# Splitting the attention weights inside the expert loop instead of in the token stage

## The chip, the cores and the metric

The kernel runs on one core of one Trainium2 chip. The metric is the device time of one execution in microseconds (us). All data are float32. A matrix product that must keep float32 accuracy is done with operands that are split into a high part (type float32r, written by a ScalarE copy) and a low part (the input minus the high part, a VectorE subtraction); three products, high times high, low times high and high times low, are summed in PSUM.

## The reference

x has 8 x 512 tokens of width 512. It is normalised without scale or shift, and the result goes through two branches that meet at the end:

```python
xn = _layernorm(x)
s = attention(xn, Wqkv_w, Wqkv_b, out_w, out_b)      # 16 heads of width 32
g = silu(moe(xn, router_w, e_bias, W_gate, W_up, W_down,
             shared_gate, shared_up, shared_down))   # 32 experts, 4 per token, capacity 160
return x + s * g
```

Each expert gathers at most 160 token rows, computes (silu(X W_gate) * (X W_up)) W_down with an inner width of 256, scales each row by its router weight and adds it to the token's row. A shared expert of inner width 512 is added for every token. Attention needs the weights qkv_wT (512 x 1536) and out_wT (512 x 512), together 4 MB.

## The kernel before, in words

The program has three phases, each a block with one hand-written instruction list per engine; engines meet only through semaphores, and all of them meet at the end of a phase.

**tokens_phase** loops over 8 batches of 512 tokens. Per batch TensorE (PE) does the gate and up products of the shared expert in four slices (gate_up(0) to gate_up(3)), transposes the next batch's normalised rows, does the router's logits and prefix counts, and the down product (down). ScalarE (ACT) and VectorE (DVE) make silu, the split parts and the routing; GpSimd (POOL) scatters 16 columns of slot numbers per batch into slot_table in DRAM. In every batch this phase also prepares 512 KB of the attention weights: SP loads them into wb_raw, ACT copies them to wb_h (L374), DVE subtracts to wb_l (L576, between place_tokens and hidden(1) in DVE's list), and SP stores both to DRAM as wb_hi and wb_lo (L245, L246).

**experts_phase** loops over 32 experts. SP's list is, per expert e: load_gu(e), which waits until gate_up(e-2) has freed its raw_gu buffer and issues the gate and up weights (L769, L770, 512 KB each); load_dn(e), which waits until the low part of the down weights of expert e-2 is made (L775); and for six values of e a call load_next(sp, part). There are two raw_gu and two raw_dn buffers. PE's list is gate_up(e+1), turn(e+2) (transposes of the gathered rows xs into tpe), down(e). ACT's list is split_dn(e+1) (dn_hi), silu(e+1), x_copy(e+2) (xt), hid_high(e+1) (he_hi), and the two scaled copies ys of expert e. DVE's list is dn_part(e) (dn_lo) and hidden(e) (hid_e, then he_lo). POOL gathers the rows of expert e+3 and scatters (adds) those of expert e to acc_rows.

load_next fills the attention phase's tiles: with expert 3 it loads all of w_hi (4 MB) from wb_hi, with experts 26 to 29 one quarter of w_lo (1 MB each) from wb_lo, with experts 28 and 29 the first batch's xT_hi and xT_lo (1 MB each), and with expert 30 the biases (qk_bias, v_bias, o_bias).

**attention_phase** uses w_hi, w_lo, xT_hi and xT_lo from SBUF; the change does not touch it.

Of the kernel before, what the change touches and what calls it, by code (L numbers as in the profile page):

```python
# [41 lines left out]

def tokens_phase(nc, consts, x, router_wT, e_bias, gateT, upT, downT, qkvT, outT,
                 xn_rows, acc_rows, table, wb_hi, wb_lo, xT):
    ident, = consts
    PICKS, WEIGHS, PLACES = 16, 6, 7
    KC = PICKS + WEIGHS + PLACES
# [1 line left out]
    with ExitStack() as ctx:  # L51
# [24 lines left out]
        sw_raw = sb("sw_raw", [P, KT, 2 * IS])  # L76
        sw_hi = sb("sw_hi", [P, KT, 3 * IS], F32R)
        sw_lo = sb("sw_lo", [P, KT, 3 * IS], F32R)
        wb_raw = sb("wb_raw", [P, 1024])
        wb_h = sb("wb_h", [P, 1024], F32R)  # L80
        wb_l = sb("wb_l", [P, 1024], F32R)

        xin = [sb(f"xin{i}", [P, TT, D]) for i in range(2)]
        xn = [sb(f"xn{i}", [P, TT, D]) for i in range(2)]
# [67 lines left out]
        bias_loaded = sem("a_bias_loaded")  # L152
        split_hi = sem("a_split_hi")
        split_lo = sem("a_split_lo")
        wb_loaded = sem("a_wb_loaded")
        wb_high = sem("a_wb_high")
        wb_split = sem("a_wb_split")
        pool_set = sem("a_pool_set")
        carried = sem("a_carried")
        wb_stored = sem("a_wb_stored")  # L160
        stat_step = sem("a_stat_step")
        var_ready = sem("a_var_ready")
        std_ready = sem("a_std_ready")
# [42 lines left out]
        @block.sync  # L206
        def _(sp):
            sp.dma_start(xin[0][:], x_v[0]).then_inc(x_loaded[0], 16)
            sp.dma_start(rw_raw[:], router_wT.rearrange("(k p) e -> p k e", p=P)).then_inc(rw_loaded, 16)
            for k in range(KT):  # L210
                for j, w in enumerate((gateT, upT)):
                    sp.dma_start(sw_raw[:, k, j * IS:(j + 1) * IS], w[k * P:(k + 1) * P, :]).then_inc(sw_loaded[k], 16)
            sp.dma_start(bias_row[:], e_bias.rearrange("(a e) -> a e", a=1).to_broadcast([P, E])
                         ).then_inc(bias_loaded, 16)
            sp.dma_start(xin[1][:], x_v[1]).then_inc(x_loaded[1], 16)
            for k in range(KT):
                sp.wait_ge(split_lo, k + 2)
                sp.dma_start(sw_raw[:, k, 0:IS], downT[k * P:(k + 1) * P, :]).then_inc(dn_loaded[k], 16)
            sp.wait_ge(ln_done, 1)
            sp.dma_start(xn_v[0], xn[0][:]).then_inc(xn_stored[0], 16)  # L220
            sp.wait_ge(xlo_done, 2)
            for part, xt in enumerate((xT_hi[0], xT_lo[0])):
                sp.dma_start(xT[0, part].rearrange("p (k s) -> p k s", k=KT), xt[:].bitcast(F32)
                             ).then_inc(xT_stored[0], 16)

            sp.wait_ge(consts_done, 10)

            def batch(n, i, u):
                c, d = u, 1 - u
# [4 lines left out]
                sp.wait_ge(wb_stored, 32 * n)
                if u == 0:
                    sp.dma_start(wb_raw[:], qkvT[bass.ts(i, P), 0:1024]).then_inc(wb_loaded, 32)
                else:
                    sp.dma_start(wb_raw[:, 0:512], qkvT[bass.ts(i, P), 1024:1536]).then_inc(wb_loaded, 16)
                    sp.dma_start(wb_raw[:, 512:1024], outT[bass.ts(i, P), :]).then_inc(wb_loaded, 16)
# [4 lines left out]
                sp.wait_ge(wb_split, n + 1)  # L244
                sp.dma_start(wb_hi[bass.ts(i, P), u * 1024:(u + 1) * 1024], wb_h[:].bitcast(F32)).then_inc(wb_stored, 16)  # L245
                sp.dma_start(wb_lo[bass.ts(i, P), u * 1024:(u + 1) * 1024], wb_l[:].bitcast(F32)).then_inc(wb_stored, 16)  # L246
# [11 lines left out]
            sp.wait_ge(wb_stored, 32 * B)  # L258
# [55 lines left out]
        def _(act):  # L314
# [40 lines left out]
            def batch(n, i, u):  # L355
# [17 lines left out]
                act.wait_ge(wb_loaded, 32 * n + 32)  # L373
                act.activation(wb_h[:], wb_raw[:], ACT.Copy).then_inc(wb_high, 1)  # L374
                silu(1)
                hid_high(1)
                if exists(n, 1):
# [22 lines left out]
        def _(dve):  # L400
# [155 lines left out]
            def batch(n, i, u):  # L556
# [15 lines left out]
                if exists(n, 1):  # L572
                    xlo(n + 1, d, 0)
                place_tokens(n)
                dve.wait_ge(wb_high, n + 1)
                dve.tensor_tensor(wb_l[:], wb_raw[:], wb_h[:].bitcast(F32), ALU.subtract).then_inc(wb_split, 1)  # L576
                hidden(1)
                hid_low(1)
                if exists(n, 1):
# [121 lines left out]
            over_batches(pe, batch)  # L701


def experts_phase(nc, consts, W_gate, W_up, W_down, xn_rows, acc_rows, table, load_next, wait_next):
    ident, = consts
    C2 = 2 * CAP
    NX = 3

    with ExitStack() as ctx:  # L709
# [55 lines left out]
        def _(sp):  # L765
# [55 lines left out]
        def _(act):  # L821
# [28 lines left out]
            for e in range(E):  # L850
# [6 lines left out]
                    hid_high(e + 1)  # L857
                if e >= 2:
                    act.wait_ge(scattered[e % 2], 32 * (e // 2))
                for h in range(2):  # L860
                    act.wait_ge(down_done, 2 * e + h + 1)
                    act.activation(ys[e % 2][:, h, :], yp[0:HALF, h, :], ACT.Copy, scale=shares[:, h, e:e + 1]  # L862
                                   ).then_inc(y_done, 1)

        @block.vector
        def _(dve):
# [730 lines left out]
def recurrent_moe_attention_kernel(nc: bass.Bass, x: bass.AP, qkv_wT: bass.AP, qkv_b: bass.AP, out_wT: bass.AP,  # L1597
# [9 lines left out]
    wb_hi = scratch("wb_hi", [D, 4 * D])  # L1607
    wb_lo = scratch("wb_lo", [D, 4 * D])
    xT = scratch("xT", [B, 2, P, KT * S])

    with ExitStack() as ctx:
        ident = ctx.enter_context(nc.sbuf_tensor("ident", [P, P], F32))
        tokens_phase(nc, (ident,), x, router_wT, e_bias, gateT, upT, downT, qkv_wT, out_wT,
                     xn_rows, acc_rows, table, wb_hi, wb_lo, xT)
# [10 lines left out]
        def load_next(sp, part):  # L1625

            def weights(tile, rows, k):
                sp.dma_start(tile[:, k, :].bitcast(F32), rows[k * P:(k + 1) * P, :]).then_inc(next_loaded, 16)

            if part == 0:  # L1630
                for k in range(KT):
                    weights(w_hi, wb_hi, k)
            elif part <= KT:
                weights(w_lo, wb_lo, part - 1)
            if part in (KT - 1, KT):
                tile = (xT_hi, xT_lo)[part - KT + 1]
                sp.dma_start(tile[:].bitcast(F32), xT[0, part - KT + 1].rearrange("p (k s) -> p k s", k=KT)
                             ).then_inc(next_loaded, 16)
# [49 lines left out]
```

## Time and profile before

| | |
|---|---|
| median of 3 runs | 1636.05 us (1633.42 to 1636.79) |
| the profiled execution | 1632.09 us, span 1630.4 us from its first to its last instruction |
| tokens phase | 0 to 345.5 us (then SP issues the slots load of the expert phase) |
| expert phase | 345.5 to about 665.7 us (then PE starts the attention phase) |
| attention phase | 665.7 us to the end |
| PE / PE weight loads / DVE / ACT / POOL busy | 90% / 72% / 63% / 58% / 60% of the span |
| mean granted TensorE clock | 0.964 |

The busy shares are averages over three phases with different limits, so they say little about a change that touches two of them; the rows further down are taken stage by stage. Times in rows are microseconds from the start of the span. "gup" is the PSUM tile of an expert's gate and up products, so its PE rows are gate_up(0) to gate_up(31) in order. An idle time in brackets is that of the engine just before the row, with what ended it. "SPq" rows are the issues of DMAs on SP's queue.

### The profile page before, as it was taken

Reading aid. Unit: us, or ns where it says so; the run is one execution under the profiler, and the core shown is the slowest. Engines: PE = TensorE matmul, PEld = TensorE weight load, DVE = VectorE, ACT = ScalarE, POOL = GpSimd, SP = SyncE. Lnnn points to the kernel's source line nnn. Section 1 sums busy time; section 2 is a strip of 40 time slices with the busy share of each in tenths; the row PEclk is TensorE's granted clock in tenths of the full one; section 3 lists DMA queues with packets and bytes.
Section 4 is the critical chain, followed back from the end, with each engine's and each line's share of the span. In section 5 each row is a group of like instructions: output and inputs, shape, how many; then the busy total and the mean of one; then the engine's idle time right before and its main releaser. Section 6 shows DMA issues by size and latency. Waiting matters only on the chain.

```text
span 1630.4 us, 23509 instructions
## 1 busy us (share of the span) xinstructions
PE 1471.1 (90%) x7572; PEld 1180.4 (72%) x7572; DVE 1026.1 (63%) x1682; ACT 938.1 (58%) x1281; POOL 980.1 (60%) x589
## 2 busy tenths in 40 slices
PE   4999999958999998488999999999999999999984
PEld 3788888847878877365877777777777777777753
DVE  6777777502222222158878788778788787887782
ACT  2444444313444444147877777777777777777773
POOL 1444444453555554247768777677687687776783
PEclk9999999979999999789999999999999999999987
DMA  8466665349989998325534625445455446254342
GB/s 292 132 216 219 221 219 189 142 137 309 262 246 247 258 312 261 55 49 120 118 73 108 159 56 152 103 93 152 81 127 130 77 113 158 51 150 109 77 130 65
DMA packets 109791, 251.40 MB, mean 154 GB/s; under 512 B 19968, under 2 KB 21024, under 8 KB 104352
## 3 DMA queue, kind: packets, MB, share of 16 engines
q1 hardware_dynamic: 90800, 220.11, 45.4%
q0 software_dynamic: 18928, 30.48, 9.8%
q8 instruction: 36, 0.59, 0.2%
q14 instruction: 27, 0.22, 0.0%
HBM read 129.37 MB, written 70.36 MB: 123 GB/s over the span
## 4 chain that ended last, share of the span: by engine, by line
PE 35%; DVE 8%; DMA 6%; issue 5%; ACT 3%; SPq 2%; POOL 1%; DVEq 0%; POOLq 0%; ACTq 0%
PE pv L1523 8%; PE aux L1473 7%; PE mx L1501 6%; PE sc L1512 5%; PE aux L1536 4%; PE aux L1483 4%; DMA k_stack<-k_lo 3%; DVE neg_max L1324 3%; ACT probs L1209 2%; DVE p_hi L1331 2%; SPq L1112 1%; DMA q_stack<-q_hi 1%; DVE ctx_sum L1337 1%; POOL p_lo L1439 1%; DVE norm L1343 1%
## 5 line engine op out<-in xcount | busy, mean ns | idle before, releaser
L1439 POOL TENSOR_TENSOR p_lo<-probs,p_hi 128x1024 fp32r<-128x1024 f32 x256 | 622.0, 2433 | 257.7 <-DVE p_hi L1331 178.2
L1324 DVE TENSOR_REDUCE neg_max<-mx 128x2 f32<-128x1024 f32 x256 | 311.2, 1216 | 36.5 <-PE mx L1501 35.7
L1209 ACT ACTIVATE probs<-sc 128x1024 f32<-128x1024 f32 x256 | 261.7, 1022 | 112.4 <-PE sc L1512 108.4
L1523 PE MATMUL pv<-p_hi,v_cols 128*96 128x512 f32 x512 | 205.4, 401 | 7.4 <-POOL p_lo L1439 7.3
L1523 PE MATMUL pv<-p_lo,v_cols 128*96 128x512 f32 x512 | 203.7, 398 | 0.0
L1501 PE MATMUL mx<-k_stack,q_stack 96*128 96x512 f32 x512 | 168.7, 412 | 38.6 <-DVE neg_max L1324 19.9
L1331 DVE CAST p_hi<-probs 128x1024 fp32r<-128x1024 f32 x144 | 131.1, 910 | 93.6 <-ACT probs L1209 86.4
L1512 PE MATMUL sc<-q_stack,k_stack 98*128 98x512 f32 x512 | 168.4, 410 | 10.6 <-ACT probs L1209 8.0
L807 POOL DMA_INDIRECT acc_rows<-ys,tokens x64 | 91.3, 1426 | 130.7 <-ACT ys L862 112.9
L305 POOL DMA_INDIRECT slot_table<-entry,slot_no x128 | 131.4, 1027 | 43.7 <-issue 43.7
L1501 PEld LDWEIGHTS mx<-k_stack,q_stack 96*128 96x128 f32 x512 | 95.2, 194 | 82.3 <-DVE neg_max L1324 32.3
L910 PEld LDWEIGHTS gup<-xt,raw_gu 128*128 128x128 f32 x1024 | 144.9, 199 | 8.3 <-DMA raw_gu<-in_W_up_dram 2.8
L910 PE MATMUL gup<-xt,raw_gu 128*128 128x160 f32 x1024 | 147.0, 303 | 3.6 <-ACT xt L830 1.8
L1215 ACT ACTIVATE p_hi<-probs 128x1024 fp32r<-128x1024 f32 x112 | 118.7, 1060 | 5.3 <-PE pv L1523 1.8
L1523 PEld LDWEIGHTS pv<-p_hi,v_cols 128*96 128x96 f32 x512 | 84.0, 164 | 43.5 <-POOL p_lo L1439 14.7
L1473 PE MATMUL aux<-xT_hi,w_hi 128*128 128x512 f32 x256 | 103.2, 403 | 13.4 <-PEq L709 12.7
L1523 PEld LDWEIGHTS pv<-p_lo,v_cols 128*96 128x96 f32 x512 | 84.4, 165 | 35.4 <-issue 0.3
L1512 PEld LDWEIGHTS sc<-q_stack,k_stack 98*128 98x128 f32 x512 | 86.6, 194 | 30.4 <-ACT probs L1209 12.3
L869 DVE TENSOR_TENSOR dn_lo<-raw_dn,dn_hi 128x1024 fp32r<-128x1024 f32 x32 | 39.3, 1228 | 109.0 <-ACT dn_hi L826 109.0
L653 PE MATMUL gu<-xT_hi,sw_hi 128*128 128x512 f32 x256 | 103.3, 403 | 0.0
L1473 PE MATMUL aux<-xT_lo,w_hi 128*128 128x512 f32 x256 | 102.5, 400 | 0.0
L1473 PE MATMUL aux<-xT_hi,w_lo 128*128 128x512 f32 x256 | 101.7, 397 | 0.0
(179 smaller groups left out, 3191.8 us busy)
## 6 DMA issues: line engine op xcount, KB each, us to landing
raw_gu<-in_W_gate_dram SPq DMA_DIRECT2D x32, 512.0 KB, 4.7
raw_gu<-in_W_up_dram SPq DMA_DIRECT2D x32, 512.0 KB, 6.2
raw_dn<-in_W_down_dram SPq DMA_DIRECT2D x32, 512.0 KB, 8.3
q_stack<-q_hi SPq DMA_DIRECT2D x128, 128.0 KB, 3.4
k_stack<-k_hi SPq DMA_DIRECT2D x128, 128.0 KB, 4.1
xT_hi<-xT SPq DMA_DIRECT2D x9, 1024.0 KB, 4.9
xT_lo<-xT SPq DMA_DIRECT2D x9, 1024.0 KB, 8.6
xin<-in_x_dram SPq DMA_DIRECT2D x8, 1024.0 KB, 7.7
```

The lines of the kernel that those rows point to most:

```text
L305: pool.indirect_dma_start(out=table, out_offset=bass.IndirectOffsetOnAxis(ap=slot_no[:, j:j + 1], axis=0), in_=entry[:, t, k, :], in_offse ...
L653: last = pe.matmul(gu[mt % 2][:, j, :], w[:, k, at:at + P], xt[:, k, :], start=(k == 0 and q == 0), stop=(k == KT - 1 and q == 2))
L910: last = pe.matmul(gup[e % 2][:, it, j * CAP:(j + 1) * CAP], raw_gu[e % 2][:, j, k, at], xt[e % 2][:, k, :], start=(k == 0), stop=(k == KT ...
L1209: act.activation(probs[pair][:], sc[:], ACT.Exp, scale=SCALE).then_inc(exp_done, 1)
L1215: act.activation(p_hi[pair][:], probs[pair][:], ACT.Copy).then_inc(phi_done[pair], 1)
L1324: dve.tensor_reduce(neg_max[h // 2][:, h % 2, 2 * tp:2 * tp + 2], mx[:], AX.X, ALU.max, negate=True).then_inc(mx_read, 1)
L1331: dve.tensor_copy(p_hi[pair][:], probs[pair][:]).then_inc(phi_done[pair], 1)
L1439: pool.tensor_tensor(p_lo[pair][:], probs[pair][:], p_hi[pair][:].bitcast(F32), ALU.subtract).then_inc(plo_done, 1)
L1473: last = pe.matmul(aux[bank][:], w[:, k, cols], xt[:, k, :], start=(k == 0 and q == 0), stop=(k == KT - 1 and q == 2))
L1501: last = pe.matmul(mx[:, n, :], stack[0][g2][0:K3, h, at], stack[1][g2][0:K3, h, :], start=True, stop=True)
L1512: last = pe.matmul(sc[:, n, :], stack[1][g2][:, h, at], stack[0][g2][:, h, :], start=True, stop=True)
L1523: last = pe.matmul(pv[h % 2][0:VW, :], v_cols[c // 2][:, 2 * pair + n, (c % 2) * 2 + h // 2, first:first + 3, :] .rearrange("p b d -> p (b ...
```

## The change

The token phase no longer touches the attention weights: its load, its split and its two stores of 512 KB per batch are gone, and so are the DRAM tensors wb_hi and wb_lo. In the expert phase load_next(sp, e - 8) is called for every expert from 2 on. For experts 8 to 15 (n = 0 to 7) it loads 512 KB of raw weights into one of two new tiles w_raw, with one DMA when n is even and two when it is odd; from n = 2 on SP first waits until split_low(n-2) has read that tile. ACT runs split_high(n) after hid_high(n+10) and ahead of ys(n+9), DVE runs split_low(n) after hidden(n+10). xT_hi and xT_lo are loaded with experts 16 and 17 and the biases with expert 18.

```diff
             def load_gu(e):
...
             for e in range(2, E):
                 load_gu(e)
                 load_dn(e)
-                part = {3: 0, E - 6: 1, E - 5: 2, E - 4: 3, E - 3: 4, E - 2: 5}.get(e)
-                if part is not None:
-                    load_next(sp, part)
+                load_next(sp, e - W_FROM)
...
                 if e >= 2:
                     act.wait_ge(scattered[e % 2], 32 * (e // 2))
+                split_high(act, e - W_FROM - 1)
                 for h in range(2):
...
             for e in range(1, E):
                 dn_part(e)
                 hidden(e)
+                split_low(dve, e - W_FROM - 2)
...
-                dve.wait_ge(wb_high, n + 1)
-                dve.tensor_tensor(wb_l[:], wb_raw[:], wb_h[:].bitcast(F32), ALU.subtract).then_inc(wb_split, 1)
...
+        def load_next(sp, n):
+
+            if 0 <= n < 2 * KT:
+                k, u = divmod(n, 2)
+                if n >= 2:
+                    sp.wait_ge(w_low, n - 1)
+                rows = slice(k * P, (k + 1) * P)
+                if u == 0:
+                    sp.dma_start(w_raw[0][:], qkv_wT[rows, 0:2 * D]).then_inc(w_loaded[0], 32)
+                else:
+                    sp.dma_start(w_raw[1][:, 0:D], qkv_wT[rows, 2 * D:3 * D]).then_inc(w_loaded[1], 16)
+                    sp.dma_start(w_raw[1][:, D:2 * D], out_wT[rows, :]).then_inc(w_loaded[1], 16)
+            if n in (2 * KT, 2 * KT + 1):
+                tile = (xT_hi, xT_lo)[n - 2 * KT]
...
+        def split_high(act, n):
+            if 0 <= n < 2 * KT:
+                k, u = divmod(n, 2)
+                act.wait_ge(w_loaded[u], 32 * (k + 1))
+                act.activation(w_hi[:, k, u * 2 * D:(u + 1) * 2 * D], w_raw[u][:], ACT.Copy).then_inc(w_high, 1)
+
+        def split_low(dve, n):
+            if 0 <= n < 2 * KT:
+                k, u = divmod(n, 2)
+                part = slice(u * 2 * D, (u + 1) * 2 * D)
+                dve.wait_ge(w_high, n + 1)
+                dve.tensor_tensor(w_lo[:, k, part], w_raw[u][:], w_hi[:, k, part].bitcast(F32), ALU.subtract
+                                  ).then_inc(w_low, 1)
```

In the rows of the changed program the line numbers are its own: load_gu is L748 and L749, load_dn is L754, load_next is L1615 to L1629, and DVE's dn_part, hidden and split_low are L847, L854 and L856, and L1643.

SP's list before, at expert 3: the down weights of expert 3, the four loads of w_hi, and the weights of expert 4.

```order
L775 DMA raw_dn<-in_W_down_dram 128x1024 [waits e_dn_low]
L1628 DMA w_hi<-wb_hi 128x2048 x4
L769 DMA raw_gu<-in_W_gate_dram 128x1024 [waits e_gu_done]
L770 DMA raw_gu<-in_W_up_dram 128x1024
L775 DMA raw_dn<-in_W_down_dram 128x1024 [waits e_dn_low]
```

Between the weights of two experts SP waited for nothing but the two buffers' own release. SP's list now, from expert 10's weights to the raw attention weights that follow expert 11's:

```order
L748 DMA raw_gu<-in_W_gate_dram 128x1024 [waits e_gu_done]
L749 DMA raw_gu<-in_W_up_dram 128x1024
L754 DMA raw_dn<-in_W_down_dram 128x1024 [waits e_dn_low]
L1615 DMA w_raw<-in_qkv_wT_dram 128x1024 [waits w_low]
L748 DMA raw_gu<-in_W_gate_dram 128x1024 [waits e_gu_done]
L749 DMA raw_gu<-in_W_up_dram 128x1024
L754 DMA raw_dn<-in_W_down_dram 128x1024 [waits e_dn_low]
L1617 DMA w_raw<-in_qkv_wT_dram 128x512 [waits w_low]
L1618 DMA w_raw<-in_out_wT_dram 128x512
```

A wait on w_low now stands between the weights of expert 10 and those of expert 11, and another one after each further expert up to 15. DVE's list before, over one expert and the start of the next:

```order
L869 TENSOR_TENSOR dn_lo<-raw_dn,dn_hi 128x1024 [waits e_dn_high]
L876 TENSOR_TENSOR hid_e<-silu_e,gup 128x320 [waits e_hlo_done,e_silu_done]
L878 TENSOR_TENSOR he_lo<-hid_e,he_hi 128x320 [waits e_hhi_done]
L869 TENSOR_TENSOR dn_lo<-raw_dn,dn_hi 128x1024 [waits e_dn_high]
L876 TENSOR_TENSOR hid_e<-silu_e,gup 128x320 [waits e_hlo_done,e_silu_done]
```

DVE's list now, at expert 10, where the first split_low stands (it is the one that the w_low wait above is for):

```order
L847 TENSOR_TENSOR dn_lo<-raw_dn,dn_hi 128x1024 [waits e_dn_high]
L854 TENSOR_TENSOR hid_e<-silu_e,gup 128x320 [waits e_hlo_done,e_silu_done]
L856 TENSOR_TENSOR he_lo<-hid_e,he_hi 128x320 [waits e_hhi_done]
L1643 TENSOR_TENSOR w_lo<-w_raw,w_hi 128x1024 [waits w_high]
L847 TENSOR_TENSOR dn_lo<-raw_dn,dn_hi 128x1024 [waits e_dn_high]
```

The subtraction stands behind both operations that need expert 10's gate and up products.

## Rows read from the trace of the kernel before

**Rows 1.** Busy time of each engine per stage; last columns PEclk, DMA share, GB/s
```profile
82.00:120.00 38.00, 37.95 (x188) 30.63 (x188) 27.98 (x83) 16.41 (x22) 17.34 (x17) 1.00 0.59 210
450.00:530.00 80.00, 75.32 (x470) 64.76 (x470) 19.99 (x27) 34.31 (x54) 42.72 (x35) 0.98 0.90 246
```

**Rows 2.** Waits between 345 and 665 us: total us, times, longest
```profile
PE tpe L898 <- DMA xs<-xn_rows,tokens: 29.1, 20, 9.3
```

**Rows 3.** PE, gate_up(3), (4), (10), (11), (12), (16), (25), (31): start, us
```profile
384.28 4.51 PE L910 MATMUL gup<-xt,raw_gu 128*128 128x160 f32 x32
...
399.65 4.62 PE L910 MATMUL gup<-xt,raw_gu 128*128 128x160 f32 x32 [0.91 <-DMA raw_gu<-in_W_up_dram]
...
454.08 4.51 PE L910 MATMUL gup<-xt,raw_gu 128*128 128x160 f32 x32
...
462.11 4.51 PE L910 MATMUL gup<-xt,raw_gu 128*128 128x160 f32 x32
...
471.55 4.51 PE L910 MATMUL gup<-xt,raw_gu 128*128 128x160 f32 x32
...
506.21 4.51 PE L910 MATMUL gup<-xt,raw_gu 128*128 128x160 f32 x32
...
586.12 4.51 PE L910 MATMUL gup<-xt,raw_gu 128*128 128x160 f32 x32
...
641.92 4.51 PE L910 MATMUL gup<-xt,raw_gu 128*128 128x160 f32 x32
```

**Rows 4.** SP's queue right behind gate_up(10), the loads of expert 12
```profile
458.62 0.33 SPq L769 DMA_DIRECT2D raw_gu<-in_W_gate_dram  x1
458.99 0.43 SPq L770 DMA_DIRECT2D raw_gu<-in_W_up_dram  x1
```

**Rows 5.** ACT around the end of gate_up(10): the split of raw_dn, and he_hi
```profile
454.87 1.04 ACT L826 ACTIVATE dn_hi<-raw_dn 128x1024 fp32r<-128x1024 f32 x1
...
460.14 0.46 ACT L839 ACTIVATE he_hi<-hid_e 128x320 fp32r<-128x320 f32 x1
```

**Rows 6.** DMA issues, 452 to 530 us: count, KB, median us to landing
```profile
raw_gu<-in_W_gate_dram SPq DMA_DIRECT2D x9, 512.0 KB, 4.7
raw_gu<-in_W_up_dram SPq DMA_DIRECT2D x9, 512.0 KB, 6.2
```

**Rows 7.** The same view, 366 to 369 us (expert 2's loads)
```profile
raw_gu<-in_W_up_dram SPq DMA_DIRECT2D x1, 512.0 KB, 4.5
```

**Rows 8.** PE after idle times: turn(0) and gate_up(0), and turn(12)
```profile
357.18 1.31 PE L898 MATMUL tpe<-ident,xs 80*128 80x80 f32 x8 [9.29 <-DMA xs<-xn_rows,tokens]
359.44 6.92 PE L910 MATMUL gup<-xt,raw_gu 128*128 128x160 f32 x32 [0.94 <-ACT xt L830]
...
467.75 1.19 PE L898 MATMUL tpe<-ident,xs 80*128 80x80 f32 x8 [1.14 <-DMA xs<-xn_rows,tokens]
```

**Rows 9.** SP's queue at the biases of expert 30, and the next load
```profile
618.23 5.62 SPq L1641 DMA_DIRECT2D qk_bias<-in_qkv_b_dram  x2
...
633.55 0.43 SPq L769 DMA_DIRECT2D raw_gu<-in_W_gate_dram  x1
```

**Rows 10.** DVE and PE in batch 0 of the token phase
```profile
48.91 1.22 DVE L576 TENSOR_TENSOR wb_l<-wb_raw,wb_h 128x1024 fp32r<-128x1024 f32 x1
50.05 0.68 DVE L561 TENSOR_TENSOR hid<-silu_g,gu 128x512 f32<-128x512 f32 x1
...
63.38 0.47 PE L681 MATMUL tp<-sw_hi,hid_hi 128*128 128x512 f32 x1 [2.22 <-DVE hid_lo L566]
...
63.97 0.63 PE L681 MATMUL tp<-sw_lo,hid_hi 128*128 128x512 f32 x1
...
66.96 0.53 PE L681 MATMUL tp<-sw_hi,hid_hi 128*128 128x512 f32 x1
67.32 0.40 PE L681 MATMUL tp<-sw_hi,hid_lo 128*128 128x512 f32 x1
```

More of the change, by code:

```diff
@@ L35, with tokens_phase @@
 ROWS = T + CAP
-def tokens_phase(nc, consts, x, router_wT, e_bias, gateT, upT, downT, qkvT, outT,
-                 xn_rows, acc_rows, table, wb_hi, wb_lo, xT):
+def tokens_phase(nc, consts, x, router_wT, e_bias, gateT, upT, downT,
+                 xn_rows, acc_rows, table, xT):
     ident, = consts
@@ L78, in tokens_phase @@
         sw_lo = sb("sw_lo", [P, KT, 3 * IS], F32R)
-        wb_raw = sb("wb_raw", [P, 1024])
-        wb_h = sb("wb_h", [P, 1024], F32R)
-        wb_l = sb("wb_l", [P, 1024], F32R)
         xin = [sb(f"xin{i}", [P, TT, D]) for i in range(2)]
@@ L154, in tokens_phase @@
         split_lo = sem("a_split_lo")
-        wb_loaded = sem("a_wb_loaded")
-        wb_high = sem("a_wb_high")
-        wb_split = sem("a_wb_split")
         pool_set = sem("a_pool_set")
         carried = sem("a_carried")
-        wb_stored = sem("a_wb_stored")
         stat_step = sem("a_stat_step")
@@ L232, in batch @@
                     sp.dma_start(xin[c][:], x_v[n + 2]).then_inc(x_loaded[c], 16)
[L234 to L239, printed above, removed]
                 sp.dma_start(acc2_v[n], zero_rows[:].unsqueeze(1).to_broadcast([P, TT, D])).then_inc(zeros_stored, 16)
@@ L243, in batch @@
                     sp.dma_start(xn_v[n + 1], xn[d][:]).then_inc(xn_stored[d], 16)
-                sp.wait_ge(wb_split, n + 1)
-                sp.dma_start(wb_hi[bass.ts(i, P), u * 1024:(u + 1) * 1024], wb_h[:].bitcast(F32)).then_inc(wb_stored, 16)
-                sp.dma_start(wb_lo[bass.ts(i, P), u * 1024:(u + 1) * 1024], wb_l[:].bitcast(F32)).then_inc(wb_stored, 16)
                 if exists(n, 1):
@@ L257, in _ @@
             sp.wait_ge(zeros_stored, 16 * B)
-            sp.wait_ge(wb_stored, 32 * B)
             for c in range(2):
@@ L372, in batch @@
                     xhi(n + 1, d, 0)
-                act.wait_ge(wb_loaded, 32 * n + 32)
-                act.activation(wb_h[:], wb_raw[:], ACT.Copy).then_inc(wb_high, 1)
                 silu(1)
@@ L701, in _, with experts_phase @@
             over_batches(pe, batch)
-def experts_phase(nc, consts, W_gate, W_up, W_down, xn_rows, acc_rows, table, load_next, wait_next):
+def experts_phase(nc, consts, W_gate, W_up, W_down, xn_rows, acc_rows, table, load_next, split_high, split_low, wait_next):
     ident, = consts
     C2 = 2 * CAP
+    W_FROM = 8
     NX = 3
@@ L1606, in recurrent_moe_attention_kernel @@
     table = scratch("slot_table", [SLOTS, 2])
-    wb_hi = scratch("wb_hi", [D, 4 * D])
-    wb_lo = scratch("wb_lo", [D, 4 * D])
     xT = scratch("xT", [B, 2, P, KT * S])
@@ L1612, in recurrent_moe_attention_kernel @@
         ident = ctx.enter_context(nc.sbuf_tensor("ident", [P, P], F32))
-        tokens_phase(nc, (ident,), x, router_wT, e_bias, gateT, upT, downT, qkv_wT, out_wT,
-                     xn_rows, acc_rows, table, wb_hi, wb_lo, xT)
+        tokens_phase(nc, (ident,), x, router_wT, e_bias, gateT, upT, downT,
+                     xn_rows, acc_rows, table, xT)
         w_hi = ctx.enter_context(nc.sbuf_tensor("w_hi", [P, KT, 4 * D], F32R))
@@ L1622, in recurrent_moe_attention_kernel @@
         o_bias = ctx.enter_context(nc.sbuf_tensor("o_bias", [P, D], F32))
-        next_loaded = ctx.enter_context(nc.semaphore("next_loaded"))
[L1625 to L1637, printed above, removed]
+        staging = ctx.enter_context(ExitStack())
@@ new lines, in recurrent_moe_attention_kernel @@
+        w_raw = [staging.enter_context(nc.sbuf_tensor(f"w_raw{i}", [P, 2 * D], F32)) for i in range(2)]
+        w_loaded = [ctx.enter_context(nc.semaphore(f"w_loaded{i}")) for i in range(2)]
+        w_high = ctx.enter_context(nc.semaphore("w_high"))
+        w_low = ctx.enter_context(nc.semaphore("w_low"))
+        next_loaded = ctx.enter_context(nc.semaphore("next_loaded"))
+        def load_next(sp, n):
[11 more added lines that the diff above has]
+                tile = (xT_hi, xT_lo)[n - 2 * KT]
+                sp.dma_start(tile[:].bitcast(F32), xT[0, n - 2 * KT].rearrange("p (k s) -> p k s", k=KT)
@@ L1638, in load_next @@
                              ).then_inc(next_loaded, 16)
-            if part == KT + 1:
-                for n in range(2):
-                    sp.dma_start(qk_bias[:, n, :], qkv_b[n * D:(n + 1) * D].rearrange("(c p) -> p c", p=P),
+            if n == 2 * KT + 2:
+                for a in range(2):
+                    sp.dma_start(qk_bias[:, a, :], qkv_b[a * D:(a + 1) * D].rearrange("(c p) -> p c", p=P),
                                  allow_slow_non_contiguous=True).then_inc(next_loaded, 16)
@@ L1646, in load_next @@
                              ).then_inc(next_loaded, 16)
+        def split_high(act, n):
[10 more added lines that the diff above has]
+                                  ).then_inc(w_low, 1)
         def wait_next(sp):
-            sp.wait_ge(next_loaded, 16 * (2 * KT + 2 + 4))
-        experts_phase(nc, (ident,), W_gate, W_up, W_down, xn_rows, acc_rows, table, load_next, wait_next)
+            sp.wait_ge(next_loaded, 16 * (2 + 4))
+        experts_phase(nc, (ident,), W_gate, W_up, W_down, xn_rows, acc_rows, table,
+                      load_next, split_high, split_low, wait_next)
+        staging.close()
         attention_phase(nc, (ident,), w_hi, w_lo, xT_hi, xT_lo, qk_bias, v_bias, o_bias, xT, x, acc_rows, out)
```

## The prediction, written before the changed kernel ran

> **What bounds the kernel now.** I read the busy time stage by stage first. In the token phase PE is busy 37.95 of 38 us per batch while DVE has 28 and ACT 16 [rows 1]: the two operations and three transfers that the change takes out of a batch lie beside PE and are worth nothing there, except where PE waits for DVE. In the expert phase PE is busy 75.3 of 80 us with the DMA engines at a share of 0.90 [rows 1]; the waits say what the rest is: PE waits for gathered rows (29.1 us in 20 places) [rows 2], and of the eight gate_ups in [rows 3] one waited for its weights, 0.91 us, behind the 4 MB load of w_hi. So the weights arrive in time, because they are asked for early. SP issues expert 12's loads at 458.62, the moment gate_up(10) (454.08 + 4.51 = 458.59) has freed the buffer [rows 3, 4], and gate_up(11) runs on the other buffer meanwhile. The gate_up starts give the pace: 8.03 us where nothing is late (454.08 to 462.11), (586.12 - 399.65) / 21 = 8.88 on average, 15.37 around the 4 MB load of w_hi (384.28 to 399.65), and (641.92 - 586.12) / 6 = 9.30 under the w_lo, xT and bias loads [rows 3]. From the end of one gate_up to the next start PE has 462.11 - 458.59 = 3.5 us of other work.
>
> **The change part by part.** *The new wait on SP.* SP's wait for split_low(n-2) sits between load_dn(e) and load_gu(e+1), with n = e - 8, so n - 2 = e - 10; and split_low(e-10) stands on DVE behind hidden(e), which needs gate_up(e). So the weights of expert e+1, so far asked for when gate_up(e-1) ended, are now asked for after gate_up(e) ended and the chain behind it has run. Queued behind SP's wait are w_raw, both halves of raw_gu and raw_dn of expert e+1; gate_up(e+1) waits for them, and with it ACT, DVE and POOL. This holds for e = 10 to 15, that is for gate_up(11) to gate_up(16). The double buffer of raw_gu is lost for these six.
>
> The price, from G, the end of gate_up(e). hid_high ends at G + 2.0 (460.14 + 0.46 against 458.59 [rows 5]). split_high has the form of the raw_dn split, 1.04 us [rows 5], split_low that of wb_l, 1.22 [rows 10]: SP goes on at G + 4.3. One or two w_raw issues (about 0.65 on average, by issues of 0.33 to 0.43) and the gate issue (0.37 to the next) put the up issue at G + 5.3 [rows 4]. No row shows a load of 512 KB + 1 MB into an emptier queue. The up half lands 6.2 us after its issue in the loaded stretch [rows 6], 4.5 us in a quiet one [rows 7]; with the 512 KB of w_raw fully ahead of it, 1.5 us more than 6.2 (the landings of gate and up lie 1.5 apart, [rows 6]). I take 6.2, as the scatter of expert e-1 runs at the same time and a quieter queue offsets w_raw. gate_up(e+1) starts at G + 11.5, with G + 9.8 and G + 13.0 as bounds, where it could start at G + 3.5.
>
> PE is then idle for 8 us in each of the six. Behind an idle of 9.29 us gate_up(0) took 6.92 us, where it takes 4.51 otherwise [rows 3, 8]; behind an idle of 1.14 us ahead of turn(12), gate_up(12) took 4.51. I take 6.92, with 4.51 as the lower bound. The six intervals from gate_up(10) to gate_up(16), 506.21 - 454.08 = 52.1 us before [rows 3], become 4.51 + 11.5 = 16.0 and five times 6.92 + 11.5 = 18.4, together 108.1: **+56.0**. The lower bound is 6 x (4.51 + 9.8) = 85.9, +33.8; the upper 17.5 + 5 x 19.9 = 117.1, +65.
>
> The Trainium skill's page "DMA: Bandwidth & Descriptors" (Anatomy of one DMA — SWDGE (gpsimd) path) says that DMA engines never wait on a semaphore, the issuing sequencer does, before it dispatches; and its Rules for kernel authors ask to issue a load early and wait late. SP's wait shows the first here [rows 4]; by the second this change is a loss, as above. The page's 2.0 us plus bytes over 436 GB/s would land the three transfers 5.6 us after the wait, an estimate: G + 9.9, some 10 us less over the six. The sum does not use it.
>
> *What follows it.* Interval 16 to 17 still holds a slow gate_up(16): 6.92 + 3.5 = 10.4 against 8.88, **+1.5**. Experts 8 and 9 carry 512 KB more without a wait: 0 to 1.5 us each, **+1.0** together. The biases held SP from 618.23 to 633.55, 15.3 us [rows 9]. They now stand between the loads of experts 18 and 19: issued some 1.4 us after gate_up(16) ends, they end at 16.7, and expert 19's up half lands at 16.7 + 0.4 + 6.2 = 23.3, where gate_up(19) could start at 3.5 + 2 x 8.88 = 21.3: **+2.0** (0 if the issues are quick in a quieter queue, 4.4 with a slow gate_up behind it).
>
> *What it saves.* The 4 MB of w_hi behind expert 3: 15.37 - 8.88, **-6.5** (-5 to -7.3). The w_lo loads, and xT and biases away from the end: 6 x (9.30 - 8.88), **-2.5** (0 to -4). In batch 0 alone PE waits for DVE (2.22 us at 63.38); that chain carries wb_l, which holds hidden(1) for 50.05 - 48.91 = 1.1 us. Without it the wait is 1.1 us; and the seven matmuls that follow in 3.0 us (63.97 to 66.96), 0.63 us long each where the next is 0.40, should go at full pace, as behind the 1.14 us idle: 3.0 x (1 - 0.40 / 0.63) = 1.1 more, together **-2.2** (-1.1 to -2.7) [rows 8, 10]. ACT's split_high ahead of ys and DVE's split_low ahead of dn_lo take 1.04 and 1.22 us on engines that idle more than half of the stage [rows 1]; PE, itself waiting for weights, covers them. Were that cover gone they would cost 6 x 2.3 us, which is already in the chain above. The attention phase is the same work.
>
> Sum: +56.0 + 1.5 + 1.0 + 2.0 - 6.5 - 2.5 - 2.2 = **+49**. The profiled execution took 1632.1, which gives 1681; the median of the runs, 1636.05, stands 4 us above it and gives 1685. I start from 1634, midway: 1683.
>
> **The rivals.** *Quick loads, PE stays fast.* If a load needs only the lower bound and gate_up keeps 4.51 us, the six intervals add 33.8, only the biases cost 2 behind them, and the savings reach their upper bounds, 14: +22, **1656**. For it: the DMA queue is emptier while PE waits. Against: 8 us of idle, and the only rows behind so long an idle are slow [rows 8].
>
> *The bytes decide, and it gets faster.* The change moves 4 MB less in the expert phase and 12 MB less in the token phase, and the expert phase has its DMA engines at 0.90 [rows 1]. If the weights still came in time, only the savings would stand: -11.2 + 2 = -9, **1625**. It decides from the point where gate_up(e+1) starts by about G + 5.3 (the six intervals then add 7 us or less, the net saving of all else). SP only goes on at G + 4.3, so the load would have to land in 1 us, and the quiet one took 4.5 [rows 7]. It would need the list order to be other than it is.
>
> *A longer tail.* The upper bounds together, with the stall at expert 19 and a slow restart: 65 + 1.5 + 3 + 4.4 - 6 = +68, **1702**. For it: w_raw ahead of the weights in one queue, and gathers and scatters beside them.
>
> **How the numbers follow.** The forecast with the middle prices 0.72, quick loads 0.12, the longer tail 0.12, the bytes 0.03, a tie from savings that cancel the stall 0.01. The range from 1656 to 1702 reaches to the first and third case and leaves out about 0.15. About 0.2% is what a measurement here can tell from no change. Faster 0.03, same 0.01, slower 0.96.
>
> **What would show it.** Right: PE waits for raw_gu about 8 us long, six times, at gate_up(11) to (16), each with its gate issue some 5 us after the end of the gate_up before; SP's list shows w_raw waiting for DVE's w_lo; gate_up behind each takes over 6 us; the interval from gate_up(3) to (4) falls to about 9; batch 0's wait falls to 1.1. Wrong: six intervals that stay at 8 to 10 us, or waits that end on gathers instead of raw_gu. The size fails if up lands much sooner than 6 us after its issue, or gate_up stays at 4.51.

## The result: 2.9% slower, by a wait in SP's list

| | before | after |
|---|---|---|
| median of the runs | 1634.85 us (4 runs, the three of the first table and one more) | 1684.22 us (4 runs, 1680.26 to 1692.18) |
| ratio | 1 | 1.0292, 95% interval 1.0254 to 1.0331 |
| profiled execution, its span | 1632.09, 1630.4 us | 1680.74, 1679.0 us |
| mean granted clock | 0.964 | 0.951 |

The page of the changed kernel has a dent (7, 5, 5, 7) in PE's busy tenths where the page before has four nines, and the granted clock falls there too. These are two lines of the changed kernel, by 40 equal slices of the span (42 us each):

```profile
PE   4999999959755799679899999999999999999975
...
PEclk9999999979977899879999999999999999999997
```

PE before:

```profile
PE   4999999958999998488999999999999999999984
```

The 11th to 14th slices (420 to 588 us) hold the experts 8 to 19, and among them gate_up(11) to (16). The waits between 345 and 715 us name what PE lacks (us in total, times, longest):

```profile
PE gup L889 <- DMA raw_gu<-in_W_up_dram: 50.5, 6, 10.1
PE tpe L877 <- DMA xs<-xn_rows,tokens: 23.0, 14, 9.4
```

Before, PE lacked expert weights only here:

```profile
PE gup L910 <- DMA raw_gu<-in_W_up_dram: 1.8, 2, 0.9
```

Gathered rows cost 23.0 us, less than the 29.1 of [rows 2]; new are six waits for expert weights. Here are the two stretches of [rows 1] again, same columns, first the token batch and then the expert stage:

```profile
82.00:120.00 38.00, 37.95 (x188) 30.61 (x187) 26.45 (x83) 15.42 (x22) 15.93 (x17) 1.00 0.48 165
450.00:530.00 80.00, 44.12 (x219) 37.81 (x217) 15.48 (x18) 22.04 (x33) 21.84 (x19) 0.79 0.47 146
```

In the batch DVE, ACT and the DMA engines have less to do and PE is busy 37.95 us as before: nothing is won there. In the expert stage PE falls from 75.32 to 44.12 us, and the DMA engines from a share of 0.90 to 0.47: they wait too, so it is not for want of bandwidth. PE's rows of gate_up(10) to (14) show the six waits' size (start, us, and in brackets the idle time before and who ended it):

```profile
444.28 4.51 PE L889 MATMUL gup<-xt,raw_gu 128*128 128x160 f32 x32
459.49 6.66 PE L889 MATMUL gup<-xt,raw_gu 128*128 128x160 f32 x32 [7.04 <-DMA raw_gu<-in_W_up_dram]
479.96 6.67 PE L889 MATMUL gup<-xt,raw_gu 128*128 128x160 f32 x32 [10.12 <-DMA raw_gu<-in_W_up_dram]
497.22 6.57 PE L889 MATMUL gup<-xt,raw_gu 128*128 128x160 f32 x32 [6.92 <-DMA raw_gu<-in_W_up_dram]
516.78 7.02 PE L889 MATMUL gup<-xt,raw_gu 128*128 128x160 f32 x32 [9.31 <-DMA raw_gu<-in_W_up_dram]
```

SP's queue says when these weights were asked for:

```profile
453.02 0.36 SPq L1615 DMA_DIRECT2D w_raw<-in_qkv_wT_dram  x1
453.43 0.40 SPq L748 DMA_DIRECT2D raw_gu<-in_W_gate_dram  x1
453.87 0.43 SPq L749 DMA_DIRECT2D raw_gu<-in_W_up_dram  x1
...
470.41 0.33 SPq L1617 DMA_DIRECT2D w_raw<-in_qkv_wT_dram  x1
470.78 0.43 SPq L1618 DMA_DIRECT2D w_raw<-in_out_wT_dram  x1
471.26 0.43 SPq L748 DMA_DIRECT2D raw_gu<-in_W_gate_dram  x1
471.73 0.43 SPq L749 DMA_DIRECT2D raw_gu<-in_W_up_dram  x1
```

gate_up(10) ends at 444.28 + 4.51 = 448.79. Before, the load of expert 11 had been asked for a whole expert earlier ([rows 4] show that of expert 12, at the end of gate_up(10)). Now it follows the wait for w_lo: the gate half is issued 4.64 us behind that end, and the up half lands 459.49 - 453.87 = 5.6 us after its own issue. The waits of SP between 345 and 715 us put a name on it, for the three even chunks (L1615) and the three odd ones (L1617):

```profile
SPq L1615 <- DVE w_lo L1643: 56.8, 3, 20.9
SPq L1617 <- DVE w_lo L1643: 47.0, 3, 16.0
```

And this is the chain between gate_up(11), which ends at 466.15, and SP's issue at 470.41, on ACT and on DVE:

```profile
466.19 0.44 ACT L812 ACTIVATE silu_e<-gup 128x320 f32<-128x320 f32 x1 [3.27 <-PE gup L889]
...
467.72 0.46 ACT L816 ACTIVATE he_hi<-hid_e 128x320 fp32r<-128x320 f32 x1
468.08 1.05 ACT L1636 ACTIVATE w_hi<-w_raw 128x1024 fp32r<-128x1024 f32 x1
```

```profile
466.66 0.49 DVE L854 TENSOR_TENSOR hid_e<-silu_e,gup 128x320 f32<-128x320 f32 x1 [2.48 <-ACT silu_e L812]
...
469.16 1.23 DVE L1643 TENSOR_TENSOR w_lo<-w_raw,w_hi 128x1024 fp32r<-128x1024 f32 x1 [0.46 <-ACT w_hi L1636]
```

The profiled executions differ by 48.6 us. Cut at gate_up starts, before against after:

| stretch | before | after | difference | predicted |
|---|---|---|---|---|
| start to gate_up(0) | 359.44 | 356.13 | -3.3 | -2.2 |
| gate_up(3) to (4) | 15.37 | 8.86 | -6.5 | -6.5 |
| (4) to (10) | 54.43 | 54.21 | -0.2 | +1.0 |
| (10) to (16) | 52.13 | 110.36 | +58.2 | +56.0 |
| (16) to (19) | 26.49 | 30.04 | +3.5 | +3.5 |
| (19) to (25) | 53.42 | 51.85 | -1.6 | 0 |
| (25) to (31) | 55.80 | 52.65 | -3.2 | -2.5 |
| (0) to (3), and from (31) to the end | | | +1.6 | 0 |

### The profile page after: what moved, and what is told of

It reads as the page before. It is cut to its first block, busy times and chain, and to the rows that moved or that the text cites. A ratio compares the mean times of both kernels' runs of the same rounds, so it can differ in the third digit from the quotient of the medians.

```text
span 1679.0 us, 23449 instructions
## 1 busy us (share of the span) xinstructions
PE 1476.6 (88%) x7572; PEld 1186.1 (71%) x7572; DVE 1026.0 (61%) x1682; ACT 937.5 (56%) x1281; POOL 972.2 (58%) x589
## 4 chain that ended last, share of the span: by engine, by line
PE 34%; DVE 8%; DMA 5%; issue 5%; ACT 3%; SPq 1%; POOL 1%; DVEq 0%; POOLq 0%; ACTq 0%
PE pv L1502 8%; PE aux L1452 7%; PE mx L1480 5%; PE sc L1491 5%; PE aux L1515 4%; PE aux L1462 4%; DMA k_stack<-k_lo 3%; DVE neg_max L1303 3%; ACT probs L1188 2%; DVE p_hi L1310 2%; SPq L1091 1%; DMA q_stack<-q_hi 1%; DVE ctx_sum L1316 1%; POOL p_lo L1418 1%; DMA gate<-acc_rows 1%
## 5 line engine op out<-in xcount | busy, mean ns | idle before, releaser
L889 PE MATMUL gup<-xt,raw_gu 128*128 128x160 f32 x1024 | 160.0, 319 | 52.3 <-DMA raw_gu<-in_W_up_dram 50.5
L889 PEld LDWEIGHTS gup<-xt,raw_gu 128*128 128x128 f32 x1024 | 157.2, 212 | 58.3 <-DMA raw_gu<-in_W_up_dram 53.3
L287 POOL DMA_INDIRECT slot_table<-entry,slot_no x128 | 127.5, 996 | 43.4 <-issue 43.4
L847 DVE TENSOR_TENSOR dn_lo<-raw_dn,dn_hi 128x1024 fp32r<-128x1024 f32 x32 | 39.2, 1225 | 146.0 <-ACT dn_hi L803 146.0
```

What stands on the lines that cost most here:

```text
L287: pool.indirect_dma_start(out=table, out_offset=bass.IndirectOffsetOnAxis(ap=slot_no[:, j:j + 1], axis=0), in_=entry[:, t, k, :], in_offse ...
L889: last = pe.matmul(gup[e % 2][:, it, j * CAP:(j + 1) * CAP], raw_gu[e % 2][:, j, k, at], xt[e % 2][:, k, :], start=(k == 0), stop=(k == KT ...
```

## Experiments

Two theories. **A, the place of SP's wait**: SP stands in front of a semaphore while the weights of the next expert stand behind it in the same list, so the double buffer of raw_gu is lost for six experts. **B, the work itself**: the 4 MB of raw weights and the eight splits by ScalarE and VectorE don't fit into the expert phase. The kernels ran in two groups, each beside the kernel before on the same chip: 1637.95 us (19 runs) for the first four, 1638.12 us (17 runs) for the others; the ratios are to these (the kernel before stood 3 us lower beside the changed kernel, 1634.85 us, so medians of different groups compare to some 3 us only).

| kernel | median us (runs) | ratio, 95% interval | (10) to (16), us |
|---|---|---|---|
| split two experts earlier | 1628.37 (8) | 0.9942, 0.9918 to 0.9966 | 53.43 |
| split one expert earlier | 1629.93 (6) | 0.9946, 0.9922 to 0.9971 | 54.40 |
| four raw tiles | 1628.8 (8) | 0.9945, 0.9921 to 0.9969 | 57.41 |
| the wait alone, in the kernel before | 1665.18 (4) | 1.0173, 1.0149 to 1.0198 | 81.42 |
| wb_l later, in the kernel before | 1636.02 (10) | 1.0001, 0.9978 to 1.0023 | 51.76 |
| one load per odd chunk | 1668.56 (4) | 1.0196, 1.0162 to 1.0231 | 101.65 |
| raw loads one place later | 1624.73 (6) | 0.9929, 0.9903 to 0.9956 | 52.10 |
| split two earlier, biases last | 1627.82 (6) | 0.9928, 0.9903 to 0.9953 | 54.75 |

**Split two experts earlier.** ScalarE and VectorE split each chunk two experts sooner, so that SP's condition is met before the next expert's weights are urgent:

```diff
-                split_high(act, e - W_FROM - 1)
+                split_high(act, e - W_FROM + 1)
-                split_low(dve, e - W_FROM - 2)
+                split_low(dve, e - W_FROM)
```

> The changed kernel with split_high and split_low of every chunk two experts earlier in the lists of ACT and DVE, so that SP's wait for w_low falls behind gate_up(e-2) instead of gate_up(e); loads, bytes and operations stay. Theory A (the place of SP's wait costs the time): no gate_up waits for raw_gu any more, the six intervals from gate_up(10) to gate_up(16) come to 52 to 58 us instead of 110, and the kernel stands 7 to 12 us below the one before, about 1625. Theory B (the 512 KB per expert and the two split operations slow these experts, wherever SP waits): the six intervals stay above 90 us and the time near 1680.

Measured: 1628.37 us, 0.6% under the kernel before. Bytes and split operations are the same, and no wait for raw_gu is left among PE's waits between 345 and 720 us; gate_up(11) and its neighbours are back at their pace:

```profile
445.46 4.51 PE L889 MATMUL gup<-xt,raw_gu 128*128 128x160 f32 x32
453.48 4.51 PE L889 MATMUL gup<-xt,raw_gu 128*128 128x160 f32 x32
462.92 4.51 PE L889 MATMUL gup<-xt,raw_gu 128*128 128x160 f32 x32
```

B falls here: the raw weights and their splits fit.

**Split one expert earlier** moves both calls by one (`e - W_FROM` and `e - W_FROM - 1`).

> The changed kernel with the splits one expert earlier. Theory A: SP goes on 4.2 us after the end of gate_up(e-1), the up half of expert e+1 lands about 12 us after it, and gate_up(e+1) could start 3.5 + 4.5 + 3.5 = 11.5 us after it: waits of 0 to 2 us at six places, the six intervals 55 to 68 us, the time between that of the run with two experts earlier and 12 us above it, 1625 to 1637. Theory B: the same time as the changed kernel, near 1684.

Measured: 1629.93 us, inside A's range; the six intervals, 54.40 us, came out just under theirs. Five small waits for raw_gu remain, 5.0 us together: the loads come just too late instead of much too late.

**Four raw tiles.** The splits stay late, but the tile that SP must wait for is one of four chunks ago:

```diff
-        w_raw = [staging.enter_context(nc.sbuf_tensor(f"w_raw{i}", [P, 2 * D], F32)) for i in range(2)]
+        w_raw = [staging.enter_context(nc.sbuf_tensor(f"w_raw{i}", [P, 2 * D], F32)) for i in range(4)]
...
-                if n >= 2:
-                    sp.wait_ge(w_low, n - 1)
+                if n >= 4:
+                    sp.wait_ge(w_low, n - 3)
```

> The changed kernel with four w_raw tiles instead of two, the splits where the change put them; SP then waits for the split of chunk n-4, which stands behind gate_up(e-2). Theory A: as with the splits two experts earlier, no wait for raw_gu, 1622 to 1630. Theory B: near 1684, as bytes and operations are the same.

Measured: 1628.8 us, and no gate_up waits for raw_gu. That its (10) to (16) takes 57.41 us goes with gathered rows: two intervals of 12.17 and 11.22 us hold waits for them of 2.5 and 1.3 us. The place of the splits on ACT and DVE is that of the changed kernel, so it isn't the place of the splits that costs, only what SP waits for.

**The wait alone.** The kernel before, with a wait of SP for the same expert's gate_up at the same six places and nothing else of the change. It ends sooner than that of the changed kernel, as no split stands behind the hidden values:

```diff
+                if 10 <= e <= 15:
+                    sp.wait_ge(hlo_done, e + 1)
```

> The kernel before with one wait more: behind the loads of experts 10 to 15 SP waits for the low part of the hidden values of the same expert; no byte and no operation is added or moved. Theory A: SP goes on 2.6 us after the end of gate_up(e), the up half lands about 6.5 us later, gate_up(e+1) starts 9 to 10 us after the end of gate_up(e); with a slow gate_up of 6.7 behind each, the six intervals come to 90 to 97 us instead of 52, the time to 1672 to 1681. Theory B: no change, 1635.

Measured: 1665.18 us, 27 us above the kernel before on this chip and under A's range: A has the direction, and B's 1635 is excluded, but the size was overrated, in the landing and in the gate_ups behind the waits (6.1 to 6.2 us where 6.7 was taken). PE's gate_up(11) and (12), and SP's loads of expert 12:

```profile
465.35 6.21 PE L912 MATMUL gup<-xt,raw_gu 128*128 128x160 f32 x32 [4.74 <-DMA raw_gu<-in_W_up_dram]
479.10 6.16 PE L912 MATMUL gup<-xt,raw_gu 128*128 128x160 f32 x32 [3.83 <-DMA raw_gu<-in_W_up_dram]
```

```profile
474.13 0.33 SPq L769 DMA_DIRECT2D raw_gu<-in_W_gate_dram  x1
474.50 0.43 SPq L770 DMA_DIRECT2D raw_gu<-in_W_up_dram  x1
```

Without w_raw ahead of it, the up half lands in 479.10 - 474.50 = 4.6 us (4.5 to 4.7 in five of the six, 5.5 in the first), near the 4.5 of [rows 7] and not the 6.2 that the expectation had. So the 58.2 us of the changed kernel divide: 81.42 - 52.13 = 29.3 come from SP waiting for expert e's hidden values at all, and the other 28.9 from what the change adds to that. How these divide further is worked out from the rows of the two executions and was not tested piece by piece. Per expert the start of gate_up moves from 7.7 to 12.1 us behind the end of the one before (means of six). Of these 4.4 us, 1.7 are the split chain (SP goes on after 4.25 us, here after 2.6), 0.7 the w_raw issues ahead of up, and 2.0 a slower landing (mean 6.8 against 4.75). The rest, 33.3 - 30.8 = 2.5 us, is five gate_ups of 6.66 instead of 6.15 us.

**One load per odd chunk.** Intervals of gate_up in the changed kernel alternate: 15.21, 20.47, 17.26, 19.56, 18.41 and 19.45 us. Odd chunks come by two DMAs of 256 KB, even ones by one of 512 KB:

```diff
-                    sp.dma_start(w_raw[1][:, 0:D], qkv_wT[rows, 2 * D:3 * D]).then_inc(w_loaded[1], 16)
-                    sp.dma_start(w_raw[1][:, D:2 * D], out_wT[rows, :]).then_inc(w_loaded[1], 16)
+                    sp.dma_start(w_raw[1][:], qkv_wT[rows, D:3 * D]).then_inc(w_loaded[1], 32)
```

> The changed kernel, with every odd chunk loaded by one DMA of 512 KB (two neighbouring column blocks of the first matrix) instead of two DMAs of 256 KB; the output projection's weights are so left out and other weights stand in their place, with the same bytes and the same instructions behind them. If the two smaller DMAs make the odd intervals of gate_up longer, the three of 19.5 to 20.5 us fall to 15 to 17.5 us and the time to 1672 to 1678 us. If it is something else that alternates from expert to expert, they stay at 19.5 to 20.5 us and the time at 1680 to 1686 us.

Measured: 1668.56 us, and the alternation is gone; behind the odd chunk gate_up(12) waits 7.29 instead of 10.12 us:

```profile
460.26 6.52 PE L889 MATMUL gup<-xt,raw_gu 128*128 128x160 f32 x32 [7.22 <-DMA raw_gu<-in_W_up_dram]
477.75 6.31 PE L889 MATMUL gup<-xt,raw_gu 128*128 128x160 f32 x32 [7.29 <-DMA raw_gu<-in_W_up_dram]
```

The up half of expert 12 lands in 477.75 - 471.88 = 5.9 us of its issue, where it took 479.96 - 471.73 = 8.2; behind the other two odd chunks the landing went from 7.4 and 7.5 us to 5.8. The time fell below the expected 1672: the six intervals give 110.36 - 101.65 = 8.7 us, the profiled execution is 14 us shorter, and 7.4 of these lie behind PE's first projection, in the attention phase, whose weights are others in this run. Where that part comes from stays open. Whether it is the count of the DMAs or their shorter rows (2 KB instead of 4 KB in each of 128 partitions) isn't told apart either. The Trainium skill's page "DMA: Bandwidth & Descriptors" (Rules for kernel authors) asks to merge small transfers into a large one; here, of transfers of 256 KB, the pair cost 1.6 to 2.4 us more at each of three places.

**Raw loads one place later.** One index changes in SP's list, so that the wait stands behind the next expert's loads:

```diff
-                load_next(sp, e - W_FROM)
+                load_next(sp, e - W_FROM - 1)
```

> The changed kernel, with each load of raw weights one place later in SP's list (behind the gate, up and down weights of the next expert); tiles, splits, bytes and semaphores as they were. Theory A (the place of SP's wait): SP is still held until 4.2 us after a gate_up ends, but the weights queued behind it are now those of the expert after the next; their up half lands about 11.4 us after that end and is wanted about 12 us after it, so that TensorE waits 0 to 2 us in each of six intervals and the time is 1626 to 1636 us. Theory B (the bytes and split operations in the expert phase): 1680 to 1688 us, as nothing of these is changed.

Measured: 1624.73 us, just below A's range. Tiles, splits and semaphores are those of the changed kernel, and SP still waits 44.8 us for w_lo in six places (24.9 and 19.9), but what stands behind it now can wait. PE's waits for raw_gu between 345 and 720 us are down from 50.5 us to:

```profile
PE gup L889 <- DMA raw_gu<-in_W_up_dram: 3.6, 5, 1.3
```

and the stage runs at full clock with the DMA engines busy (columns as in [rows 1]), where the changed kernel had the second row in the same window:

```profile
444.00:555.00 111.00, 103.60 (x657) 88.80 (x656) 37.28 (x45) 55.12 (x83) 61.90 (x50) 1.00 0.99 301
```

```profile
444.00:555.00 111.00, 60.53 (x315) 52.68 (x314) 20.62 (x24) 29.14 (x43) 34.02 (x28) 0.79 0.50 152
```

This version beats both kernels, by 0.7% the one before; from the two split-earlier versions and the four tiles it can't be told apart (the intervals overlap).

**wb_l later, in the kernel before.** Does wb_l's place on VectorE cost the 2.2 us of batch 0 [rows 10]?

```diff
-                dve.wait_ge(wb_high, n + 1)
-                dve.tensor_tensor(wb_l[:], wb_raw[:], wb_h[:].bitcast(F32), ALU.subtract).then_inc(wb_split, 1)
                 hidden(1)
                 hid_low(1)
                 if exists(n, 1):
...
+                dve.wait_ge(wb_high, n + 1)
+                dve.tensor_tensor(wb_l[:], wb_raw[:], wb_h[:].bitcast(F32), ALU.subtract).then_inc(wb_split, 1)
```

> The kernel before, with one instruction of VectorE moved in the token phase: the subtraction that makes wb_l stands behind the second half's hid_lo instead of ahead of it; everything is still computed. If wb_l's 1.1 us on VectorE in the middle of batch 0 is what TensorE waits for, batch 0's wait of 2.22 us becomes 0.9 to 1.1 us, the token phase ends 1.5 to 3.5 us earlier, and the time is 0.1 to 0.2% below the kernel before. If the wait comes from the bytes of the split weights or from ScalarE's copy, it stays at 2.2 us and the time is unchanged.

Measured: 1636.02 us, a ratio of 1.0001: in the time nothing can be seen, and a gain of 0.1 to 0.2% lies within the interval. In the trace the wait is 0.49 us, with another of 0.90 six us later, and the matmuls behind it run at full pace:

```profile
61.75 0.47 PE L681 MATMUL tp<-sw_hi,hid_hi 128*128 128x512 f32 x1 [0.49 <-DVE hid_lo L566]
62.06 0.39 PE L681 MATMUL tp<-sw_hi,hid_lo 128*128 128x512 f32 x1
...
67.45 0.51 PE L681 MATMUL tp<-sw_hi,hid_hi 128*128 128x512 f32 x1 [0.90 <-DVE hid_lo L566]
```

But the kernel with the wait alone, whose token phase is word for word that of before, shows this at the same place:

```profile
62.98 0.48 PE L681 MATMUL tp<-sw_hi,hid_hi 128*128 128x512 f32 x1 [1.30 <-DVE hid_lo L566]
63.29 0.39 PE L681 MATMUL tp<-sw_hi,hid_lo 128*128 128x512 f32 x1
...
67.71 0.50 PE L681 MATMUL tp<-sw_hi,hid_hi 128*128 128x512 f32 x1
```

So the 2.22 us and the slow matmuls of [rows 10] did not come back in a second execution of the same instructions (one profile of each, and perhaps another chip): they are no fixed cost of this code. The end of this block, the first matmul on lg_sum, came at 69.28 us there, at 67.35 in the second execution, at 66.12 with wb_l moved and at 66.31 in the changed kernel. wb_l thus holds this block up by 1.0 to 1.2 us; the remaining 1.9 were no saving. But the move gives most of it back: at its new place (62.13 to 63.33 us) wb_l stands ahead of the next hid_lo on VectorE, and the next matmul on hid_hi starts at 67.45 us against 67.71, a gain of 0.3. Only the changed kernel, which has no wb_l, keeps it (66.67 us, a gain of 1.0). So the unchanged time of the moved version says nothing about what wb_l costs.

**Split two earlier, biases last.** The four bias loads move from expert 18 to expert 31:

```diff
-            if n == 2 * KT + 2:
+            if n == 23:
```

> The version with the split two experts earlier, with the four bias loads moved from expert 18 to expert 31. If the bias transfers, with their many small pieces, are what makes the gathered rows of expert 19 or 20 late, the stretch from gate_up(16) to gate_up(19) falls from 28.7 to about 26.5 us, and the end of the expert phase does not grow by more than 0.5 us: 1 to 3 us below that version. If the long interval there has another cause (the weights of 19 queued behind the biases, or the gathers alone), the stretch stays at 28 to 29 us or the loss turns up at expert 31 instead, and the time is the same within 1 us.

Measured: 1627.82 us against 1628.37, the same. The stretch (16) to (19) fell to 25.28 us as the first reading had it, but (19) to (25) grew from 51.71 to 57.03: the intervals of over 11 us, each behind 1 to 3 us of waiting for gathered rows, stand elsewhere in this execution. One profile each can't tell whether the biases moved them or chance did, and the time shows no gain.

## Why the prediction was right, and which steps were not

Forecast 1683 us, measured 1684.22; the sum was +49 against one execution, and the profiled pair differs by 48.6. The mechanism was right, but an agreement this close is partly luck: by the table of stretches the terms miss by -1.6 to +2.2 us each, and these cancel.

- **The new wait and its place**: right. Six waits, at gate_up(11) to (16), 50.5 us together (8.4 each), and four ways around the wait each bring the time under that of before without taking a byte or a split away. SP went on 4.23 and 4.26 us after the gate_up, 4.3 was worked out.
- **The price of a load**: somewhat low. The up half took 5.6, 8.2, 5.5, 7.4, 6.3 and 7.5 us, 6.8 on average, where 6.2 was taken. The reason given, that a quieter queue offsets the w_raw ahead, holds for even chunks; odd ones cost some 2 us more, which was not foreseen. gate_up(e+1) started at G + 12.1 on average instead of 11.5; the mean is inside 9.8 to 13.0, two of the odd ones (13.8 and 13.1) are not. The six starts add 3.6 us to the sum, and five gate_ups that were shorter than taken give back 1.3.
- **The slow gate_up**: 6.36 to 7.02 us, 6.69 on average, where 6.92 was taken. What it ran at stands in the windows around gate_up(11), where the column behind POOL's is the granted clock:

```profile
444.00:452.00 8.00, 8.00 (x53) 7.08 (x52) 2.48 (x4) 4.34 (x7) 4.85 (x4) 1.00 0.37 56
452.00:456.00 4.00, 0.45 (x3) 0.00 (x0) 1.00 (x1) 1.00 (x2) 1.62 (x2) 1.00 0.66 169
456.00:459.40 3.40, 0.00 (x0) 0.00 (x0) 0.00 (x0) 0.00 (x0) 2.79 (x3) 0.63 0.99 377
459.50:462.00 2.50, 2.50 (x9) 2.50 (x10) 0.00 (x0) 0.13 (x1) 0.36 (x1) 0.50 1.10 290
462.00:464.00 2.00, 2.00 (x10) 2.00 (x10) 1.04 (x1) 0.92 (x1) 0.00 (x0) 0.58 0.39 131
464.00:466.00 2.00, 2.00 (x17) 2.00 (x17) 0.18 (x1) 0.00 (x0) 0.00 (x0) 1.00 0.00 0
```

  PE stands idle for 7.04 us, the clock falls to the lower of its two levels (1.2 GHz, 0.50) within that time, gate_up starts on it, and it is back at 1.00 by 464. That is 2.2 us for each wait; the five in the stretch (10) to (16) make 33.3 - 5 x 4.51 = 10.7 of its 58.2 us. The Trainium skill's page "TensorE: Matmul & The Clock Gate" (HAM oscillation — how this bites in real kernels) describes just this, a wait for a DMA after which the next tile starts cold, each time anew; the trace agrees in all six: the first 2.0 to 3.2 us of each gate_up were granted 0.50.
- **Behind the wait**: the interval (16) to (17) was 10.40 us, as predicted, but the kernel before took 9.47 there and not the mean of 8.88 that the term was set against, so it adds 0.9 and not 1.5. Chunks 0 and 1 cost nothing (-0.2 instead of +1.0).
- **The stall at expert 19**: wrong in its mechanism; the sum of +3.5 for (16) to (19) agreed by chance (0.9 from the slow gate_up(16) and 2.6 from the interval to gate_up(19), where 1.5 and 2.0 were taken). The step took the biases' issue from [rows 9], 15.3 us, and had expert 19's weights late. It took 6.1 us, from 562.87 to the end of the last issue:

```profile
562.87 0.98 SPq L1625 DMA_DIRECT2D qk_bias<-in_qkv_b_dram  x2
563.89 4.50 SPq L1627 DMA_DIRECT2D v_bias<-in_qkv_b_dram  x1
568.43 0.51 SPq L1629 DMA_DIRECT2D o_bias<-in_out_b_dram  x1
...
569.58 0.34 SPq L748 DMA_DIRECT2D raw_gu<-in_W_gate_dram  x1
```

  and the weights were in time; what PE waited for there were gathered rows, and the matmuls behind were slow again. Whether the bias transfers made these rows late stays open:

```profile
579.71 1.34 PE L877 MATMUL tpe<-ident,xs 80*128 80x80 f32 x8 [2.14 <-DMA xs<-xn_rows,tokens]
580.78 0.69 PE L902 MATMUL yp<-dn_hi,he_hi 128*80 128x512 f32 x1
```

- **Savings**: the 4 MB of w_hi gave 6.5 us, as worked out. The w_lo loads and biases gave 3.2 us for 2.5. Batch 0 was mis-sized: 1.0 to 1.2 us are wb_l's, near the bound of 1.1; the 2.2 was read from an execution that had lost 1.9 us that another execution of the same code did not lose. The profiled pair shows -3.3 because it contains both.
- **The rival that the bytes decide**: its sign and rough size were right where its condition holds. With the loads in time the kernel is faster than before, 1624.73 to 1629.93 us in four versions, 8 to 13 us below the kernel before beside them; 9 below had been worked out, with the 2.2 of batch 0 in it.

## What to carry to other kernels

SP issued its loads in the order of its list, so a semaphore wait put into it delayed everything listed behind it, the wait alone by 27 us in all: before adding one, look at when its condition is met and at which loads stand behind it. If these are the next step's operands, the wait belongs behind them; here that took one changed index and turned +2.9% into -0.7%. A term read from a single stall in a single profile is worth no more than that execution; a second profile of the same code did not show about half of one such term.

## What the hardware showed that was not expected

- Two DMAs of 256 KB (rows of 2 KB) ahead of a load delayed it by 1.6 to 2.4 us more than one DMA of 512 KB (rows of 4 KB) did: 8.2, 7.4 and 7.5 against 5.9, 5.8 and 5.8 us for the same three up halves, and the alternation vanished with the pair.
- SP's issue of the same four bias loads took between 4.3 us (moved to expert 31) and 15.3 us [rows 9] in ten profiles, 6.1 in the changed kernel. What sets it was not found.
- From SP's release to the landing of the up half the Trainium skill's page "DMA: Bandwidth & Descriptors" (Anatomy of one DMA — SWDGE (gpsimd) path) gives, by its 2.0 us plus bytes over 436 GB/s, an estimate of 4.4 us for 1 MB and 5.6 us with w_raw ahead, taking all of the bytes as one transfer; the page fits a single DMA issued by GpSimd. Measured: 5.0 us in the kernel with the wait alone (474.13 to 479.10), 6.5 and 9.6 us in the changed kernel (453.02 to 459.49, 470.41 to 479.96). All lie above the estimate, by 0.6 us without w_raw ahead, by 0.9 with one w_raw load and by 4.0 with two.
